# Decay attention: scores computed twice, the first softmax in place in PSUM, and another order of work in each step

## What was changed

The scores of a step are computed twice. The first result goes to the one tile `bS`, where VectorE subtracts the maximum and ScalarE takes the exponential in place (before, both went to SBUF tiles `ex`); the scan reads it from there, one scan instruction for each head instead of one for both. The second result goes to the other tile `bR`, two turns later, and only the multiplication by the decay reads it. The scores of the next step wait for the scan of this one, no longer for the multiplication of the step before. The four overwritten matmuls are gone. The attention output is turned back into `bO` rather than into `bT`, which the transposes of the probabilities use alone. Query and key tiles have three buffers instead of two. The four engines' loops are put in another order: the multiplication by the decay comes one turn later relative to the scan, as does the rest of the second softmax, and the group work (norms, convolution, projections) is moved between turns. The diff is cut; left out are the moves of GpSimd's, ScalarE's and the group work and of VectorE's reciprocals, which change no operation and no shape.

```diff
-    KEEP_V, KEEP_P, KEEP_T = 3, 3, 8
-    WARM = 4
+    KEEP_Q, KEEP_V, KEEP_P, KEEP_T = 3, 3, 3, 8
...
-        bS = [m_.ps(f"d_S{u}", [P, 2, 512]) for u in range(2)]
+        bS, bR = [m_.ps(f"d_{name}", [P, 2, 512]) for name in ("S", "R")]
         bT, bO, X0, X1 = [m_.ps(f"d_{name}", [P, 512]) for name in ("T", "O", "X0", "X1")]
...
-        FIRST, LAST = -16, NQ + 8
+        FIRST, LAST = -16, NQ + 12
...
-                def scores(K):
+                def scores(K, bank, made):
                     m, j = K // PAIRS, K % PAIRS
-                    u, s, c = K % 2, m % 2, j // 2
-                    if j == 0:
-                        pe.wait_ge(G["q_kept"], 2 * (m + 1))
-                        pe.wait_ge(G["k_kept"], m + 1)
-                    if K >= 2:
-                        pe.wait_ge(U["weighed"], K - 1)
+                    s, c = m % KEEP_Q, j // 2
                     for e in range(2):
-                        nc.tensor.matmul(bS[u][:, e, 0:SEG], ident_b[:], hide[:], start=True, stop=False)
+                        nc.tensor.matmul(bank[:, e, 0:SEG], ident_b[:], hide[:], start=True, stop=False)
...
-                            last = nc.tensor.matmul(bS[u][:, e, cols],
+                            last = nc.tensor.matmul(bank[:, e, cols],
...
-                    last.then_inc(U["scored"], 1)
+                    last.then_inc(U[made], 1)
...
                 def turn(K, e):
                     w = 2 * K + e
                     pe.wait_ge(U["exped2"], K + 1)
                     if w >= 1:
                         pe.wait_ge(U["pT_kept"], w)
-                    if K % 2 and e == 0 and quad_there((K - 3) // 2):
-                        pe.wait_ge(Q["y_made"], (K - 3) // 2 + 1)
...
-                        pe.wait_ge(Q["attT_kept"], i)
+                        pe.wait_ge(Q["y_made"], i)
...
-                    if step_there(K):
-                        scores(K)
-                        if quad_there((K - 6) // 2):
-                            pe.wait_ge(Q["attT_kept"], (K - 6) // 2 + 1)
-                        for _ in range(WARM):
-                            nc.tensor.matmul(bO[:], ident_b[:], fill[:], start=True, stop=True)
+                    if K % 2 and quad_there(i):
+                        values(i)
...
+                    if step_there(K + 1):
+                        if (K + 1) % PAIRS == 0:
+                            pe.wait_ge(G["q_kept"], 2 * ((K + 1) // PAIRS + 1))
+                            pe.wait_ge(G["k_kept"], (K + 1) // PAIRS + 1)
+                        if K >= 0:
+                            pe.wait_ge(U["scanned"], K + 1)
+                        scores(K + 1, bS, "scored")
...
+                    if step_there(K - 1):
+                        if K - 1 >= 1:
+                            pe.wait_ge(U["weighed"], K - 1)
+                        scores(K - 1, bR, "rescored")
...
+                        pe.wait_ge(Q["attT_kept"], i + 1)
+                        for b in range(GB):
+                            cols = slice(b * P, (b + 1) * P)
+                            last = nc.tensor.transpose(bO[:, cols], attT[:, cols], ident[:])
+                        last.then_inc(Q["back"], 1)
...
+                    if step_there(K + 1):
+                        act.wait_ge(U["shifted"], 2 * (K + 2))
+                        nc.scalar.activation(bS[:, :, 0:SEG], bS[:, :, 0:SEG], ACT.Exp).then_inc(U["exped"], 1)
...
-                    if step_there(K):
-                        u = K % 2
-                        dve.wait_ge(U["scored"], K + 1)
-                        if K >= 2:
-                            dve.wait_ge(U["exped"], K - 1)
-                        nc.vector.tensor_reduce(mx[u][:, 1], long(bS[u]), AX, ALU.max).then_inc(U["max_made"], 1)
-                        nc.vector.tensor_reduce(mx[u][:, 0], short(bS[u]), AX, ALU.max).then_inc(U["max_made"], 1)
-                        dve.wait_ge(U["max_made"], 2 * K + 1)
-                        if K >= 2:
-                            dve.wait_ge(U["scanned"], K - 1)
-                        nc.vector.tensor_tensor(long(ex[u]), long(bS[u]), wide(mx[u], 1, P), ALU.subtract)\
-                            .then_inc(U["shifted"], 1)
-                        dve.wait_ge(U["max_made"], 2 * K + 2)
-                        nc.vector.tensor_tensor(short(ex[u]), short(bS[u]), wide(mx[u], 0, HALF), ALU.subtract)\
-                            .then_inc(U["shifted"], 1)
-                    i = (K - 6) // 2
-                    if K % 2 == 0 and quad_there(i):
+                    if step_there(K - 1):
+                        u = (K - 1) % 2
+                        dve.wait_ge(U["exped"], K)
+                        if K - 1 >= 2:
+                            dve.wait_ge(U["placed"], K - 2)
+                        for e in range(2):
+                            last = nc.vector.tensor_tensor_scan(later[u][:, 1 + e * SEG:1 + (e + 1) * SEG], cont[:],
+                                                                bS[:, e, 0:SEG], 0.0, ALU.mult, ALU.add)
+                        last.then_inc(U["scanned"], 1)
+                    if step_there(K - 3):
+                        u, w = (K - 3) % 2, (K - 3) % KEEP_P
+                        dve.wait_ge(U["weighed"], K - 2)
+                        if K - 3 >= 2:
+                            dve.wait_ge(U["shifted2"], K - 4)
+                        nc.vector.tensor_reduce(mx2[u][:, 1], long(p2[w]), AX, ALU.max).then_inc(U["max2_made"], 1)
+                        nc.vector.tensor_reduce(mx2[u][:, 0], short(p2[w]), AX, ALU.max).then_inc(U["max2_made"], 1)
...
+                    if step_there(K):
+                        u = K % 2
+                        dve.wait_ge(U["scored"], K + 1)
+                        nc.vector.tensor_reduce(mx[u][:, 1], long(bS), AX, ALU.max).then_inc(U["max_made"], 1)
+                        nc.vector.tensor_reduce(mx[u][:, 0], short(bS), AX, ALU.max).then_inc(U["max_made"], 1)
+                        dve.wait_ge(U["max_made"], 2 * K + 1)
+                        nc.vector.tensor_tensor(long(bS), long(bS), wide(mx[u], 1, P), ALU.subtract)\
+                            .then_inc(U["shifted"], 1)
+                        dve.wait_ge(U["max_made"], 2 * K + 2)
+                        nc.vector.tensor_tensor(short(bS), short(bS), wide(mx[u], 0, HALF), ALU.subtract)\
+                            .then_inc(U["shifted"], 1)
...
+                    if step_there(K - 2):
+                        u, w = K % 2, (K - 2) % KEEP_P
+                        dve.wait_ge(U["decay_made"], K - 1)
+                        dve.wait_ge(U["rescored"], K - 1)
+                        if K - 2 >= KEEP_P:
+                            dve.wait_ge(U["turned"], 2 * (K - 1 - KEEP_P))
+                        nc.vector.scalar_tensor_tensor(p2[w][:], decay[u][:], 1e-5, bR[:, :, 0:SEG],
+                                                       ALU.max, ALU.mult).then_inc(U["weighed"], 1)
```

More of the change, by code:

```diff
@@ L1263, in phase_decay_attention @@
         hT, hTr = m_.sb("d_hT", [P, 2 * P]), m_.sb("d_hTr", [P, SEG])
-        qT = [m_.sb(f"d_qT{u}", [P, 2, 4 * P]) for u in range(2)]
-        kT = [m_.sb(f"d_kT{u}", [P, 2, 2 * P]) for u in range(2)]
+        qT = [m_.sb(f"d_qT{u}", [P, 2, 4 * P]) for u in range(KEEP_Q)]
+        kT = [m_.sb(f"d_kT{u}", [P, 2, 2 * P]) for u in range(KEEP_Q)]
         v = [m_.sb(f"d_v{u}", [P, 6, NH, STRIP]) for u in range(KEEP_V)]
@@ L1268, in phase_decay_attention @@
         rtot = [m_.sb(f"d_rtot{u}", [P, 2, 2, 2]) for u in range(2)]
-        ex, decay = [[m_.sb(f"d_{name}{u}", [P, 2, SEG]) for u in range(2)] for name in ("ex", "decay")]
+        decay = [m_.sb(f"d_decay{u}", [P, 2, SEG]) for u in range(2)]
         later = [m_.sb(f"d_later{u}", [P, 1 + 2 * SEG]) for u in range(2)]
@@ L1336, in _ @@
                     m, j = K // PAIRS, K % PAIRS
+                    if j == 2:
+                        n = m + 4
+                        if there(n):
+                            pool.wait_ge(G["mean_made"], n + 1)
+                            after(pool, "squared", n - 1)
+                            after(pool, "xn_made", n - 1)
+                            pool.tensor_tensor(hc[:], H[:, n * GB:(n + 1) * GB, :], over(mean[:], D), ALU.subtract)\
+                                .then_inc(G["centred"], 1)
@@ new lines, in _ @@
+                    if j == 0:
+                        n = m - 3
+                        if there(n):
+                            hs = H[:, n * GB:(n + 1) * GB, :]
+                            pool.tensor_tensor(hs, hs, cb[:, None, :].to_broadcast([P, GB, D]), ALU.add)\
+                                .then_inc(G["biased"], 1)
+                        n = m + 3
+                        if there(n):
+                            pool.wait_ge(G["rstd_made"], n + 1)
+                            after(pool, "x_turned", n - 1)
+                            pool.wait_ge(G["centred"], n + 1)
```

(156 more changed lines are left out.)

206 lines of the change are left out of this document (50 added, 156 removed).

## The program it belongs to

```python
scores = jnp.einsum('bhqd,bhkd->bhqk', q, k) / jnp.sqrt(jnp.float32(dk))
mask = jnp.tril(jnp.ones((s, s), bool))
p_ = jax.nn.softmax(jnp.where(mask, scores, -1e+32), axis=-1) * mask
distcum = jnp.cumsum(p_, axis=-1)
disttotal = p_.sum(-1, keepdims=True)
idx = jnp.arange(s)
pos = jnp.abs(idx[:, None] - idx[None, :]).astype(jnp.float32)
dist = jax.lax.stop_gradient(jnp.sqrt(jnp.clip((disttotal - distcum) * pos, 0.0)))
gamma = -jax.nn.softplus(gammas)[None]
total_effect = jnp.clip(jnp.exp(dist * gamma), 1e-05, 100000.0)
scores = jnp.where(mask, scores * total_effect, -1e+32)
p = jax.nn.softmax(scores, axis=-1)
p = p.at[:, :, 0, :].set(0.0)
out = jnp.einsum('bhqk,bhkd->bhqd', p, v)
```

## Baseline

| | |
|---|---|
| time, median of 3 runs | 2976.33 us (2963.36 to 3005.37) |
| the profiled execution's own time | 2998.8 us |
| its span in the profile | 2997.0 us |
| granted TensorE clock over the span | 0.827 |
| busy over the span | PE 85%, VectorE 65%, ScalarE 49%, GpSimd 40% |
| first scan to last scan of the decay attention | 1547.4 to 2776.8 us |

### Its profile

One profiled execution on the slowest core, in us unless ns is written; L12 is line 12 of the kernel. 1 busy time (PEld: TensorE's weight loads), 2 busy tenths in 40 slices (PEclk: granted clock), 3 DMA queues, 4 the chain that ended last, 5 costly groups with the idle time before them and its releaser, 6 DMA issues. The chain is left out here.

```text
span 2997.0 us, 53514 instructions
## 1 busy us (share of the span) xinstructions
PE 2547.2 (85%) x19027; PEld 1571.6 (52%) x19120; DVE 1943.2 (65%) x3929; ACT 1480.3 (49%) x2886; POOL 1211.0 (40%) x1544
## 2 busy tenths in 40 slices
PE   6998599998799999999848888888788788887486
PEld 5887377776222222222236666555555566655275
DVE  5996377775666666666556666666776766667524
ACT  2443266665333333333326565666666765566432
POOL 6661144443000000000036555555665765565271
PEclk9997599998899999999967666676886976677587
DMA  1110000000000000000000000000000000000002
GB/s 46 42 41 9 7 2 2 2 2 2 17 1 1 1 1 1 1 1 1 23 1 1 1 1 1 1 1 1 1 1 1 2 1 1 1 1 2 4 1 56
DMA packets 31464, 21.28 MB, mean 7 GB/s; under 512 B 24537, under 2 KB 28633, under 8 KB 31220
## 3 DMA queue, kind: packets, MB, share of 16 engines
q0 software_dynamic: 6144, 9.84, 1.4%
q1 hardware_dynamic: 25076, 8.22, 1.2%
HBM read 13.86 MB, written 4.19 MB: 6 GB/s over the span
## 5 line engine op out<-in xcount | busy, mean ns | idle before, releaser
L1390 POOL TENSOR_TENSOR d_decay<-d_later,d_posg 128x768 f32<-128x768 f32 x128 | 232.6, 1817 | 476.1 <-DVE d_later L1789 476.1
L1123 ACT ACTIVATE act<-c_h 128x512 f32<-128x512 f32 x352 | 210.2, 597 | 405.3 <-PE c_h L1054 405.3
L1054 PE MATMUL c_h<-flatT,e_w 64*128 64x512 f32 x704 | 396.9, 644 | 10.4 <-DVE owner L1200 10.2
L1210 DVE TENSOR_TENSOR hid<-c_wb,prod 128x512 f32<-128x512 f32 x352 | 243.1, 691 | 239.9 <-PE c_wb L1063 231.1
L1055 PE MATMUL c_h<-flatT,e_w 64*128 64x512 f32 x704 | 397.0, 644 | 0.0
L1431 PE MATMUL d_T<-ident,d_p 128*128 128x128 f32 x768 | 171.3, 345 | 174.7 <-ACT d_pT L1565 96.5
L1026 POOL TENSOR_TENSOR H<-H,c_turned 128x256 f32<-128x256 f32 x32 | 23.4, 731 | 689.3 <-ACT c_turned L1117 689.3
L1789 DVE TENSOR_TENSOR_SCAN d_later<-d_cont,d_ex 128x768 f32<-128x768 f32 x128 | 225.2, 1759 | 73.2 <-ACT d_ex L1583 73.2
L1750 DVE TENSOR_REDUCE d_mx<-d_S 128x4 f32<-128x512 f32 x128 | 88.5, 692 | 244.6 <-PE d_S L1418 244.6
L1431 PEld LDWEIGHTS d_T<-ident,d_p 128*128 128x128 f32 x768 | 112.5, 175 | 245.0 <-issue 233.4
L1218 DVE TENSOR_TENSOR prod<-c_h,act 128x512 f32<-128x512 f32 x352 | 239.6, 681 | 0.2
(11 more groups left out here) (347 smaller groups left out, 6141.4 us busy)
## 6 DMA issues: line engine op xcount, KB each, us to landing
out_h<-g_Y SPq DMA_DIRECT2D x8, 512.0 KB, 4.0
rows<-in_table,idx POOLq DMA_INDIRECT x128
e_w<-in_e_w SPq DMA_DIRECT2D x1, 704.0 KB
d_cont<-in_d_cont SPq DMA_DIRECT2D x1, 384.0 KB
e_w<-in_e_w SPq DMA_DIRECT2D x1, 352.0 KB
d_conv<-in_d_conv SPq DMA_DIRECT2D x1, 320.0 KB
d_wqk<-in_d_wqk SPq DMA_DIRECT2D x1, 256.0 KB
d_pos<-in_d_pos SPq DMA_DIRECT2D x1, 192.0 KB
```

Source lines behind the costliest of these rows:

```text
L1054: nc.tensor.matmul(b1[u][:], w13[0:D, cols], flatT[0:D, x], start=True, stop=True).then_inc(h1_made, 1)
L1123: nc.scalar.activation(act1[q % 2][:], b1[q % 2][:], ACT.Silu).then_inc(activated, 1)
L1210: nc.vector.tensor_tensor(hid[q % KEEP_HID][:], bw[u][:], prod[u][:], ALU.mult).then_inc(weighted, 1)
L1390: pool.tensor_tensor(decay[u][:], later[u][:, 0:2 * SEG].rearrange("p (e s) -> p e s", e=2), posg[:, h:h + 2, :], ALU.mult).then_inc(U["pl ...
```

## A guess before measuring

TensorE at a low clock was taken to bound most of the 128 decay attention steps; 8.1 us of work plus 0.6 us of gaps gave 8.7 us against 9.6, 115 us less: 2860 us, range 2740 to 3060 us.

## Measured

| | before | after |
|---|---|---|
| time, median | 2985.47 us (2963.36 to 3028.9, 10 runs) | 2679.81 us (2662.19 to 2698.27, 10 runs) |
| profiled execution | 2998.8 us, span 2997.0 us | 2676.48 us, span 2674.6 us |
| granted TensorE clock over the span | 0.827 | 0.911 |
| busy PE, VectorE, ScalarE, GpSimd | 85%, 65%, 49%, 40% | 90%, 71%, 55%, 45% |
| first to last scan | 1547.4 to 2776.8 us | 1564.4 to 2452.4 us |

The account below looks back on a forecast made before the run.

Parts of the forecast that it names:

- The waits to be filled: Decay attention: VectorE waits 1.9 us per step for scores and 0.6 us for the exponential; most of these 2.5 us can be filled.
- TensorE's work per step: Decay attention: four overwritten matmuls (1.4 us) go, a second scoring (2.1 us) comes; about 8.9 us at a clock of 0.71.
- The clock: TensorE's granted clock in the decay attention rises from 0.71 to about 0.78, bringing 8.9 us of work to 8.1 us.
- The gaps: TensorE's idle time per decay attention step, put at about 0.6 us on top of its work.
- The floor: Near full TensorE speed, VectorE's 6.4 us and the scan, score, shift, exponential cycle leave about 7.8 us a step, 2750 us.
- The opposite way out: Removed 512-column matmuls held the clock; at 0.64 a step takes 10.4 us, 3075 us; slower by over 2%: chance 0.25.
- In place in PSUM: Softmax of the decay attention: the prediction gave it no term; VectorE's own work was to stay the same.

## Review

### Why the prediction was right on the mechanism and wrong on the size

The prediction was 2860 us, 115 us less, with a range of 2740 to 3060 us; measured were 2680 us, 306 us less. The direction was right. The steps that failed are the clock that it expected, 0.78 where 0.92 was measured, the gaps it left, 0.6 us a step against 0.2, and the floor that it put at 7.8 us a step, which set the low end of its range.

**Main cause.** The new order of work on the four engines, with the waits and buffers that belong to it, which fills the waits of the cycle scan, scores, maximum and subtraction, exponential, and with which the granted clock rose from 0.71 to 0.92. VectorE's idle time in the stage fell from 411 to 102 us and TensorE's waits before the transposes from 169 to 2 us. Of the 342 us that the stage got shorter, 185 are TensorE's idle time (207 to 22 us) and 157 its busy time (1023 to 866 us), which fell at the higher clock although its work grew. At about equal TensorE load the new order gave 360 us (2984 to 2624 us, with the four overwritten matmuls in both kernels) and 297 us (3092 to 2795 us, with them and the second scoring left out). It raised the clock in both pairs, from 0.71 to 0.98 and from 0.63 to 0.75; by which property of the new sequence is not shown. A bank of its own for the turned-back attention output, tried in the old order (with the overwritten matmuls grouped by eight), gave 86 us. Moving ScalarE's copy-out ahead of the exponential as well, still in the old order, lost that again (2972 us), since the wait went to the exponential. What the others are worth (scores started right after the scan, the weighing a turn later, the group work moved, the softmax in place, a third buffer for queries and keys) was not tried one by one; they were only shown together.

**The waits to be filled**: right. Of VectorE's 2.5 us a step of waiting for scores and exponential, 0.6 us are left (318 to 80 us in all). A further wait that the forecast did not have went too: 85 us in which VectorE waited for the convolution of the group work, 1.6 us after.

**TensorE's work per step**: right. It was put at 8.9 us at a clock of 0.71, which is 6.9 us at 0.92; measured 866/128 = 6.8 us.

**The clock**, the term that was mis-sized most: it was guessed to rise from 0.71 to 0.78, and rose to 0.92. That is 8.1 - 6.9 = 1.2 us a step, about 155 us. The guess had no row behind it. The 0.71 it started from was also low: the profiled execution had a clock of 0.827 over its span, and twenty others of the same kernel had 0.829 to 0.860.

**The gaps**: put at 0.6 us a step, measured (888 - 866)/128 = 0.2 us, some 55 us. With the 0.1 us by which TensorE's work came out lower, that makes up the stage's miss: 128 steps of 8.7 us are 1114 us, and it took 888 us, 226 us less. Only 180 us of this show in the time, since the phases ahead of the stage took 19 us longer and the profiled execution before, from which the steps were taken, was 22 us over the median from which the forecast subtracted.

**The floor**: a step was said to take about 7.8 us even near full speed. The cycle takes 6.4 us, and at full clock the kernel ran 6.5 us a step (6.4 us with the four matmuls in place of the second scoring). Adding up the links (scan 1.8, scores 1.5, maximum and subtraction 2.0, exponential 0.8 us, with 0.3 us of hand-overs) gives 6.4 us. The prediction did not write this sum out; 6.4 us a step would have put the floor near 2570 us instead of 2750, and the range would have reached lower.

**The opposite way out** (the removed 512-column matmuls held the clock): half right. Taken away in the old order they cost 108 us and the clock fell from 0.71 to 0.63. In the new order the stage had a clock of 0.98 with them, 0.92 with the second scoring, 0.75 with neither. So the second scoring (matmuls of 16 rows and two bf16 ones of 384 columns) does part of their work: it costs 56 us against the four matmuls, and gives 115 us against nothing. The forecast priced this way out at a clock of 0.64; the new order kept it at 0.75 even with neither load.

**In place in PSUM**: rightly left out of the sum. The subtraction takes 690 ns against 681, the exponential 799 against 840, and over the stage the two scans together 229.5 us against 225.2. For the exponential, the Trainium skill's "VectorE: DVE Perf Modes", in its section on the TRN2 errata, gives ScalarE, at 1.2 GHz, a fixed part of 224 cycles from SBUF and 172 from PSUM, both into SBUF; by it a move of the source would save 43 ns, as an estimate, and the trace, with 41 ns though the output lies in PSUM too, agrees.

The Trainium skill says in "TensorE: Matmul & The Clock Gate", section "Part 1: The HAM clock gate", that the lower clock is the default and that TensorE's activity lifts it. The runs agree as far as load at equal order goes: 0.63 against 0.71, and 0.75 against 0.98. It takes more than the busy share of the records to foretell it: 98.5% busy went with 0.67 in the old order.

### What to carry to other kernels

Write out the cycle that ties one step to the next, link by link, with the durations of the trace; where it is shorter than the step, there are waits that an order of work may fill, down to the cycle (6.4 us here, where the step was 9.6) or to the work of the busiest engine. When waits are removed one at a time in an old order, each may come back somewhere else (86 us won by one move and lost by the next here), so change who works during which link, and look at all engines' waits at once. Where TensorE runs at a mixed clock, price a change at both levels and at the clock that a denser schedule may bring, and treat work taken from TensorE as a possible loss: with a second scoring of 1.7 us a step this kernel was 115 us faster than without.

### What the runs showed of the hardware

- The granted clock did not follow the busy share of TensorE's records: 0.67 at 98.5% (old order, repeated scoring in one row group), 0.98 at 93% (new order, four matmuls), 0.75 at 87% (new order, neither). Nor did the clock alone foretell the time: with the same matmuls in the old order the stage took 1087 us at 0.81 and, with ScalarE's copy-out moved, 1177 us at 0.80.
- 2048 matmul records of 16 rows took 341.1 us when all read the same 16 rows and 182.6 us when neighbours alternated between two row groups, in the same run and stretch. The first also wrote into one PSUM bank and the second into two by turns, and the runs do not tell these causes apart. The Trainium skill says in "TensorE: Matmul & The Clock Gate", section "Part 3: Packing small matmuls — row/col tiling", that a weight load overlaps matmuls in flight only when its row group differs; the numbers fit that, but do not show it.
- VectorE's subtraction and ScalarE's exponential run in place in PSUM at the price of SBUF output within 5% (690 against 681 ns, 799 against 840 ns).
